# Rounding of the experts' inner tokens moved from VectorE to ScalarE, with new orders of calls on all engines

## What was changed

The rounding of hT into hh leaves the VectorE call gate_e and becomes a ScalarE copy, round_h, between the load of a later expert's rounding (e_top) and scale_part. Beside it the calls of all five lists (TensorE, VectorE, ScalarE, GpSimd, SyncE) are put in other orders, in the loop body and in the lists of the first and the last heads; no call is added or dropped beside it. The core of the diff is the loop bodies' beginning and the experts; the other parts change orders in the same manner.

```diff
@@ -449,52 +449,52 @@
 
             weights(1)
             zero_images()
-            send_low(0, L)
+            weights(2)
             send_nb(0)
             fetch_nb(0)
+            send_low(0, L)
             send_low(0, F)
-            weights(2)
             fetch_blocks(0)
             send_solved(0)
             fetch_solved(0)
+            send_low(1, F)
             send_nb(1)
-            send_low(1, F)
             send_low(1, L)
             fetch_blocks(1)
+            fetch_nb(1)
             weights(3)
-            fetch_nb(1)
             send_solved(1)
             fetch_solved(1)
 
             for h in range(2, H - 2):
                 p = h - 1
-                send_low(h, L)
...
@@ -1099,167 +1099,167 @@
 
             for h in range(2, H - 2):
                 n, p, o = h + 1, h - 1, h - 2
-                copy_nbt(p)
+                f_s(h, L)
                 if h > 2:
                     square_o(h - 3)
-                f_s(h, L)
+                copy_nbt(p)
                 tap(h, CK)
                 copy_u(o, 0)
                 copy_x(5, o, F)
                 f_s(h, F)
+                copy_x(6, o, F)
                 copy_u(o, 1)
-                copy_x(6, o, F)
                 f_d(h, L)
                 raise_blocks(p)
+                f_d(h, F)
+                copy_u(o, 2)
                 gate(h)
-                copy_u(o, 2)
                 silu(h, CK)
                 w_top(n)
-                init_kr(h, L)
                 copy_u(o, 3)
                 tap(h, CV)
+                init_kr(h, L)
+                lower_t(p)
                 take_odd(h)
                 copy_krt(p, L)
-                lower_t(p)
-                f_d(h, F)
                 copy_u(o, 4)
                 take_first(h)
                 silu(h, CV)
-                init_kr(h, F)
                 tap(h, CQ)
                 copy_u(o, 5)
                 copy_x(4, p, L)
+                copy_krt(p, F)
                 silu(h, CQ)
+                copy_x(4, p, F)
+                init_kr(h, F)
+                copy_u(o, 6)
                 scale_ow(o)
-                copy_x(4, p, F)
                 squares(h, KL)
-                copy_u(o, 6)
-                copy_krt(p, F)
                 squares(h, KF)
                 squares(h, QF)
                 copy_x(5, p, L)
+                copy_u(o, 7)
                 copy_x(6, p, L)
-                copy_u(o, 7)
...
@@ -1279,12 +1279,19 @@
                     ins = nc.scalar.activation(part[:, e % 2, b], DN[e % 2][1][:, b], ACT.Copy, scale=wexp[:, e, 2 + b:3 + b])
                 ins.then_inc(part_e, 1)
 
+            def round_h(e):
+
+                wait(act, dn_mm, e - 1)
+                act.wait_ge(h_e, e + 1)
+                nc.scalar.copy(hh[e % 2], hT[e % 2]).then_inc(h_high, 1)
+
             for e in range(E + 1):
                 act.wait_ge(gu_mm, e + 1)
                 wait(act, h_e, e - 1)
                 nc.scalar.activation(sg[e % 2], GU[e % 2][0], ACT.Silu).then_inc(silu_e, 1)
                 if SPLITS <= e + 2 <= E:
                     e_top(e + 2)
+                round_h(e)
                 if e >= 2:
                     scale_part(e - 2)
             scale_part(E - 1)
...
@@ -1665,267 +1672,267 @@
                 n, p, o = h + 1, h - 1, h - 2
                 add_s(o, 1)
                 copy_tt(6, o, F)
+                take_kk(4, p, F)
                 take_qk(4, p)
-                take_kk(4, p, F)
                 add_r(o, 2)
                 take_kk(5, p, L)
                 solve_small(p)
                 add_s(o, 2)
                 solve_pairs(p, 4)
                 add_r(o, 3)
+                solve_pairs(p, H - 8)
                 take_kk(6, p, L)
-                solve_pairs(p, H - 8)
+                solve_end(p)
+                take_kk(5, p, F)
+                take_qk(5, p)
                 add_s(o, 3)
-                solve_end(p)
                 if h > 2:
                     mean_square(h - 3)
                 conv(h, CV, 1)
-                take_qk(5, p)
                 add_r(o, 4)
                 conv(h, CV, 2)
-                take_kk(5, p, F)
                 if h > 2:
                     add_out(h - 3, 0)
                 conv(h, CV, 3)
+                take_kk(1, h, L)
+                take_qk(6, p)
                 add_s(o, 4)
-                take_qk(6, p)
                 take_kk(6, p, F)
-                take_kk(1, h, L)
                 add_r(o, 5)
                 conv(h, CQ, 1)
                 conv(h, CQ, 2)
-                conv(h, CQ, 3)
-                add_s(o, 5)
                 if h > 2:
                     add_out(h - 3, 1)
+                add_s(o, 5)
+                conv(h, CQ, 3)
                 add_r(o, 6)
-                take_kk(2, h, L)
                 add_t(4, p, L)
                 copy_tt(4, p, L)
+                add_s(o, 6)
+                take_kk(2, h, L)
+                init_at(h)
+                add_r(o, 7)
                 take_kk(0, h, F)
-                add_t(4, p, F)
-                add_s(o, 6)
-                init_at(h)
                 take_qk(0, h)
                 copy_tt(5, p, L)
                 add_t(5, p, L)
-                copy_tt(4, p, F)
-                add_r(o, 7)
-                take_qk(1, h)
+                add_t(4, p, F)
                 init_r(h, L)
                 init_r(h, F)
                 take_kk(1, h, F)
+                take_qk(1, h)
+                take_kk(2, h, F)
...
@@ -1952,8 +1959,6 @@
                 dve.wait_ge(silu_e, e + 1)
                 wait(dve, dn_mm, e - 1)
                 nc.vector.tensor_tensor(hT[e % 2], sg[e % 2], GU[e % 2][1], ALU.mult).then_inc(h_e, 1)
-                dve.wait_ge(h_e, e + 1)
-                nc.vector.tensor_copy(hh[e % 2], hT[e % 2]).then_inc(h_high, 1)
                 dve.wait_ge(h_high, e + 1)
                 nc.vector.tensor_tensor(hl[e % 2], hT[e % 2], hh[e % 2].bitcast(FP), ALU.subtract).then_inc(h_low, 1)
 
...
@@ -2437,25 +2442,25 @@
                 y_(o, 2)
                 proj_g(h)
                 u_(o, 2)
-                level(6, p, L)
                 s_(o, 2)
+                level(5, p, F)
                 y_(o, 3)
                 proj(h, CV)
                 u_(o, 3)
-                turn_k(p, L)
-                s_(o, 3)
+                level(6, p, L)
                 if h > 2:
                     o_sums(h - 3, h)
-                level(5, p, F)
+                s_(o, 3)
+                turn_k(p, L)
                 y_(o, 4)
                 if h > 2:
                     out_(h - 3, 0)
+                level(6, p, F)
                 level(1, h, L)
                 u_(o, 4)
-                s_(o, 4)
-                level(6, p, F)
                 if h > 2:
                     out_(h - 3, 1)
+                s_(o, 4)
                 proj(h, CQ)
                 y_(o, 5)
                 level(2, h, L)
@@ -2464,259 +2469,259 @@
                 x_(4, p, L)
                 s_(o, 5)
                 x_(4, p, F)
-                turn_qk(h, KL)
                 y_(o, 6)
                 t_(4, p, L)
+                turn_qk(h, KL)
                 u_(o, 6)
                 turn_qk(h, KF)
-                turn_qk(h, QF)
                 tt_(4, p, L)
-                level(0, h, F)
                 t_(4, p, F)
                 x_(5, p, L)
                 s_(o, 6)
+                turn_qk(h, QF)
+                level(0, h, F)
                 diag(h)
+                proj_f(n, L)
+                y_(o, 7)
+                level(3, h, L)
+                t_(5, p, L)
+                tt_(5, p, L)
+                level(1, h, F)
+                u_(o, 7)
+                turn_v(h, L)
+                x_(6, p, L)
                 tt_(4, p, F)
-                y_(o, 7)
-                tt_(5, p, L)
-                t_(5, p, L)
-                turn_v(h, L)
-                level(1, h, F)
-                proj_f(n, L)
-                u_(o, 7)
                 turn_v(h, F)
-                x_(6, p, L)
-                level(3, h, L)
+                outputs(o)
                 tt_(6, p, L)
                 turn_nb(h)
                 level(2, h, F)
-                outputs(o)
                 proj(n, CK)
+            level(3, H - 3, F)
             u_(H - 4, 0)
-            level(3, H - 3, F)
             x_(5, H - 4, F)
+            proj_f(H - 2, F)
             s_(H - 4, 0)
...
```

More of the change, by code:

```diff
@@ L678, in _ @@
             level(1, 0, F)
-            pair_blocks(1, 0, F)
+            pair_blocks(3, 0, L)
+            pair_blocks(4, 0, L)
+            pair_blocks(2, 0, F)
             level(2, 0, F)
-            pair_blocks(2, 0, F)
+            pair_blocks(5, 0, L)
             level(3, 0, L)
-            pair_blocks(4, 0, L)
+            pair_blocks(3, 0, F)
             level(3, 0, F)
-            pair_blocks(3, 0, F)
+            level(4, 0, L)
+            level(5, 0, L)
+            level(6, 0, L)
+            level(4, 0, F)
+            init(1, L)
```

(264 more changed lines are left out.)

498 lines of the change are left out of this document (238 added, 260 removed).

## The computation

```python
q = _short_conv(x @ q_w, q_conv_w)          # 4 taps, silu; k and v alike
gk = -jnp.exp(A_log)[:, None] * jax.nn.softplus(x @ f_w1 @ f_w2 + dt_bias)
beta = jax.nn.sigmoid(x @ b_w)
def step(S, inp):                           # per token and head
    S = S * jnp.exp(g_t)[..., None]
    err = v_t - jnp.einsum('bhk,bhkv->bhv', k_t, S)
    S = S + b_t[..., None, None] * (k_t[..., None] * err[..., None, :])
    return S, jnp.einsum('bhk,bhkv->bhv', q_t, S)
# o: rms norm, times sigmoid(gate), @ o_w;  x = layernorm(x + o)
g = jnp.einsum('th,ehi->tei', xt, Wg)
u = jnp.einsum('th,ehi->tei', xt, Wu)
y = jnp.einsum('tei,eih->teh', jax.nn.silu(g) * u, Wd)
routed = jnp.einsum('tke,tk,teh->th', oh, w, y)
shared = jax.nn.silu(xt @ sWg) * (xt @ sWu) @ sWd
# x = layernorm(x + routed + shared)
```

## Where the time went without the edit

| | |
|---|---|
| median of 3 runs | 911.96 us (910.79 to 945.98) |
| profiled execution | 917.16 us, slowest core's span 915.4 us |
| spans of the 8 cores | 897.7 to 915.4 us, mean granted clock 0.973 to 0.984 |
| TensorE busy | 845.8 us (92%) |
| VectorE, GpSimd, ScalarE busy | 669.5, 638.1 and 512.9 us (73%, 70%, 56%) |
| chain that ended last | TensorE 74%, VectorE 11%, DMA 5%, issue 4%, GpSimd 4%, ScalarE 1% |

### One profiled run, no edit

The page is one execution under the profiler, slowest core; times in us unless marked ns, Lnnn a source line. Parts: engine busy times, 40 slices in busy tenths (PEclk is TensorE's granted clock), DMA queues, the critical chain, the costliest instruction groups (busy, mean ns, idle before and its releaser), DMA issues.

```text
span 915.4 us, 19915 instructions; the slowest of 8 cores (897.7 to 915.4 us)
## 1 busy us (share of the span) xinstructions
PE 845.8 (92%) x6756; PEld 772.3 (84%) x6756; DVE 669.5 (73%) x1511; ACT 512.9 (56%) x1190; POOL 638.1 (70%) x932
## 2 busy tenths in 40 slices
PE   5677989999999999999999999999999898999995
PEld 3566979898989898989898989898989797889884
DVE  3547685969696969696969696969695867246996
ACT  2647474757575757575757575757564541224552
POOL 4377786878787878787878777777687575223874
PEclk9789999999999999999999999999999999799998
DMA  5103121313131303130313030303030111610300
GB/s 145 47 19 84 29 75 29 74 32 79 30 80 27 82 27 82 28 82 26 84 27 82 24 85 16 94 16 94 13 96 12 36 52 33 189 49 15 91 1 23
DMA packets 112371, 50.47 MB, mean 55 GB/s; under 512 B 53264, under 2 KB 107664, under 8 KB 112272
## 3 DMA queue, kind: packets, MB, share of 16 engines
q1 hardware_dynamic: 112272, 49.20, 20.7%
HBM read 37.06 MB, written 12.12 MB: 54 GB/s over the span
## 4 chain that ended last, share of the span: by engine, by line
PE 74%; DVE 11%; DMA 5%; issue 4%; POOL 4%; ACT 1%; SPq 0%; POOLq 0%; DVEq 0%; ACTq 0%
PE a L2043 26%; PE ch L2043 12%; PE lvF L2043 10%; PE tiL L2043 8%; PE lvL L2043 6%; PE tiF L2043 6%; DMA blk<-scr_A 2%; DVE pre L1332 2%; PE a L2130 2%; DMA scr_A<-NTK 2%; PE a L2151 1%; POOL NTK L650 1%; DMA const<-in_const 1%; DVE SL L1530 1%; POOL FL L653 1%
## 5 line engine op out<-in xcount | busy, mean ns | idle before, releaser
L650 POOL TENSOR_TENSOR NTK<-NTK,PB 128x256 f32<-128x256 f32 x192 | 125.9, 656 | 123.9 <-PE lvL L2043 74.8
L1332 DVE SCALAR_TENSOR_TENSOR pre<-a,const,pre 128x1023 f32<-128x1023 f32 (+1 forms) x144 | 157.5, 1094 | 15.9 <-ACT pre L890 14.6
L2043 PE MATMUL lvF<-FF,NTK 128*128 128x128 f32 (+3 forms) x896 | 121.1, 278 | 10.3 <-DVE NTK L1383 4.9
L2043 PEld LDWEIGHTS lvF<-FF,NTK 128*128 128x128 f32 (+3 forms) x896 | 107.9, 178 | 14.6 <-issue 9.1
L653 POOL TENSOR_TENSOR FF<-FF,PB 128x512 f32<-128x512 f32 x96 | 107.6, 1121 | 0.0
L2043 PE MATMUL lvL<-FL,NTK 128*128 128x64 f32 (+4 forms) x768 | 91.2, 262 | 5.8 <-POOL FL L653 4.7
L2043 PEld LDWEIGHTS lvL<-FL,NTK 128*128 128x128 f32 (+3 forms) x768 | 85.3, 179 | 9.0 <-issue 4.2
L1021 ACT COPY U<-ch 128x128 f32<-128x128 f32 x128 | 33.8, 264 | 99.9 <-PE ch L2043 99.3
L2043 PE MATMUL a<-xh,whh 128*128 128x512 f32 (+1 forms) x192 | 75.1, 391 | 1.6 <-DVE pre L1332 1.5
L2043 PE MATMUL a<-xh,whl 128*128 128x512 f32 (+1 forms) x192 | 70.6, 368 | 0.0
L2043 PE MATMUL a<-xl,whh 128*128 128x512 f32 (+1 forms) x192 | 70.3, 366 | 0.0
(11 more groups left out here) (334 smaller groups left out, 2478.8 us busy)
## 6 DMA issues: line engine op xcount, KB each, us to landing
wh<-in_heads SPq DMA_DIRECT2D x16, 512.0 KB, 4.0
scr_A<-NTK SPq DMA_DIRECT2D x32, 256.0 KB, 2.3
TM<-scr_T SPq DMA_DIRECT2D x16, 512.0 KB, 4.1
TT<-scr_TT SPq DMA_DIRECT2D x16, 512.0 KB, 5.4
soft<-in_experts SPq DMA_DIRECT2D x6, 384.0 KB, 3.4
ow<-in_o_w SPq DMA_DIRECT2D x16, 128.0 KB, 3.9
wh<-in_experts SPq DMA_DIRECT2D x3, 384.0 KB, 3.6
R<-in_xT SPq DMA_DIRECT2D x2, 512.0 KB, 9.1
```

What stands on the lines that cost most here:

```text
L650: nc.gpsimd.tensor_tensor(kl, kl, bcast(pl[:, :, 1:2], [P, C * HALF // n, n]), ALU.mult)
L1332: nc.vector.scalar_tensor_tensor(dst, src, w, dst, ALU.mult, ALU.add).then_inc(conv_done if back == HALO else conv_step, 1)
L2043: return nc.tensor.matmul(o, l, r, start=start, stop=stop)
```

## A guess before measuring

TensorE was taken to set the experts' pace, so the time had to come from the orders: 0.3 (last expert) - 6 (heads) - 2 (start) - 1 (clock), about -8.7 us, thus 903.5; predicted 904 us, between 893 and 917.

## Measured

The kernel now needs 3.1% more time.

The changed kernel takes 941.55 us (939.0 to 945.87), against 911.84 for the kernel before: a ratio of 1.031 with a 95% interval of 1.027 to 1.036. It is 3.1% slower. All eight cores are longer, 931.1 to 939.7 us instead of 897.7 to 915.4.

A forecast was written before the change was run, and what follows sets the result against it.

The forecast's parts named there:

- Experts: Experts' stretch: TensorE alone sets 4.18 us per expert, so taking about 1.07 us of rounding off VectorE is worth next to nothing.
- Last expert: Last expert, where TensorE waits 2.2 us for the subtraction: one more hand-over between engines costs some 0.3 us.
- Heads: Heads, 92 to 740 us: better interleaving takes a quarter to a third of TensorE's 22 us of waits, 6 us less.
- The strongest way to the other side: Repeated loop body: a moved call waits for a producer moved behind it, 1.5 us in each of 12 passes, 927 us.
- Start: First 92 us: TensorE's waits for decay and level updates shrink by 2 us; 10.2 us for the constants stays.
- four waits: First 92 us: TensorE's waits for the decay and level updates, given as 4.9, 4.5, 2.5 and 2.2 us.
- Clock: Slowest core's dip to 0.53 of its clock, 780 to 790 us: the stall ahead may move or go, 1 us less.
- The sum: Whole kernel: 0.3 - 6 - 2 - 1 = about -8.7 us, thus 903.5 us.

## Review

### Why the prediction was wrong

Forecast were 904 us, between 893 and 917; measured were 941.55, against 911.84 for the kernel before. The main cause of the loss: in every pass of the changed kernel's loop SyncE issues a 512 KB load of weights ahead of a 256 KB store, that of the L half's low blocks (L is the earlier 512 tokens, F the core's own), for which the fetch of the blocks waits. The store then lands 4.66 us after its issue, and the fetch goes out 5.67 us behind the F half's store instead of 2.35. ScalarE and VectorE wait for the fetched blocks with the chunk chain's U and state queued behind them, and TensorE waits for those. With these two calls swapped back, and every other part of the change kept, the kernel took 913.2 us, a ratio of 1.000 (0.997 to 1.003) to the kernel before. With the order kept and the load cut to 64 KB it took 911.0 us.

- **Experts: TensorE sets the pace at 4.18 us, so moving the rounding is worth next to nothing. Right.** With the rounding alone moved in the kernel before the time was 915.3 us, ratio 0.9996 (0.996 to 1.003), with VectorE at 39.8 of 50 us instead of 48.95 and TensorE at 50.00 of 50 in both.
- **Last expert: 0.3 us for one more hand-over between engines. The cost was right, its effect wrong in sign, and small.** From the end of hT's product to the start of the subtraction it took 0.74 us instead of 0.49. But the subtraction itself took 0.69 us instead of 1.64, with GpSimd idle beside it and not at work, and TensorE's wait fell from 2.2 to 1.7 us, now for a later VectorE call.
- **Heads: "A better interleaving may take a quarter to a third" of 22 us of TensorE's waits, 6 us less. This step failed.** It read the change as a new order of the chunk chain's calls, priced it by the waits that the trace of before showed, and put the orders on SyncE at nothing without a reason. The new orders on the other engines gave no gain: the waits for the state and R did go (11.7 us to under 2), others came in their place, and with the two SyncE calls swapped back all waits from 92 to 740 us add up to 23 us, before to 22. The order on SyncE cost 2.93 us in each pass on the slowest core, 32.2 us in 11, with TensorE's wait for U up from 7.8 to 30.5 us. In the kernel before both stores went out ahead of the load. The full diff puts the L half's store behind it, and the trace of before could have told the slack: where ScalarE didn't wait for the blocks, it took them 4.3 us behind the fetch, and they landed 3.9 us behind it (medians), so some 0.4 us were left.
- **The strongest way to the other side: a call that waits for a producer moved behind it, 1.5 us in each of 12 passes, 927 us. Right in kind, too cheap, and outside the range given.** The call is a fetch, its producer a store, and the pass lost 2.93 us. That is more than the wait alone. Of the 32.2 us, 21.7 are idle time of TensorE; 10.5 are longer busy time for the same 4,218 matmuls, at a mean granted clock of 0.97 instead of 1.00. With the two calls swapped back the clock in the loop was 1.00 and the busy time 489.9 us (changed kernel 503.0, before 492.5), so the dips come and go with the late fetch; the clock wasn't changed by itself.
- **Start: 2 us less. About right.** The first fetch of blocks came at 66.3 us instead of 68.9, medians over all cores of the four kernels with the new start and of the four with the old one; between the changed kernel and the kernel before alone it was 67.0 against 67.6, with 3 to 5 us between the cores of each. The 2.2 to 4.9 us that the forecast calls four waits are sums over seven. **Clock: 1 us less. Wrong:** beside the dip of 10 us behind the heads, the slowest core before had one of the 11 windows of 48 us between 130 and 658 us below 1.00; the slowest core of the changed kernel had 8.
- **The sum.** 8.7 us off 911.96 are 903.3 and not 903.5, which changes nothing.

A rival, that the cost lay only in what stood behind the block copies in ScalarE's list, fell: with U moved ahead of them the kernel still took 938.0 us, since TensorE's wait for U, 30.5 us, became 6.9, and 21.0 us of waiting for the state on VectorE took its place. The order of SyncE's loop is enough by itself: put alone into the kernel before it gave 954.6 us, and 918.0 us with the weights' load behind both stores. Of the 954.6 us some 8 belong to the place where the new loop meets the old list of the last heads.

The Trainium skill bears on the queue. Its page "DMA: Bandwidth & Descriptors", section "Queues, rings and completion order", says that all DMAs which SyncE issues share one ring on each DMA engine, and that each engine consumes descriptors in ring order. By that rule a store issued behind a big load waits for the load's share on each engine that both use. The runs agree: the store landed 4.66 us after its issue behind 512 KB, while behind 64 KB the fetch that waits for it went out 2.49 us after the store's issue (429.76 to 432.25). And "Perfetto Trace Analysis", section "Tensor Engine Instruction (MATMUL, LD_WEIGHTS)", calls ScalarE and VectorE strictly first in, first out; the run with U moved ahead of the block copies, in which the wait went from ScalarE's list to VectorE's, agrees.

### What to carry to other kernels

A load that is needed a pass later belongs behind the store that something waits for in this pass, even if it costs only half a microsecond to issue: what it costs is its bytes ahead of the urgent transfer. In a diff that reorders calls, read SyncE's list too, and compare for each DMA the time of landing with the time at which its consumer takes the data: that is the slack. A consumer's wait of nearly zero doesn't tell it; here some 0.4 us were left, and the changed order took over 2. And a call that waits for a DMA in an in-order list delays all that stands behind it in the list, on every engine that has such a call.

### What the runs showed of the hardware

- A stall of TensorE of 2.26 us before its matmuls on U, with 0.74 of 3 us busy, was followed by 3 us at a granted clock of 0.55. In the kernel before, a stall of 2.1 us before 780.64 us stands at the same place as the dip to 0.53. Another stall of the changed kernel, of 2.24 us, was followed by a clock of 1.00. So a short wait repeated in every pass can cost more than its own length: here 21.7 us more of idle time came with 10.5 us more of busy time.
- With the rounding off VectorE its neighbours in the experts' stretch were slower, not quicker: the subtraction went from 1.53 and 1.67 us to 1.79 and 1.82 us (means of its two buffers), and GpSimd's add from 1.46 to 1.75 us. The rounding itself took 1.07 and 0.96 us on VectorE (means of its two buffers) while GpSimd was at work most of the time, 0.43 us at the last expert, where GpSimd was idle for part of it, and 0.62 us on ScalarE. Why the two slowed each other more wasn't tried; in this kernel neither is on the chain.
